# Softmax denominators of a cross-attention kernel: TensorE sums two running sums, VectorE leaves out their last addition

### Which function is being tuned?

```python
xq = _ada_ln(x_q, t_vec, Wss_q, bss_q)
xkv = _ada_ln(x_kv, t_vec, Wss_kv, bss_kv)
q = (xq @ Wq + bq).reshape(B, Lq, nh, dh)
kv = (xkv @ Wkv + bkv).reshape(B, Lkv, 2, nh, dh)
k = kv[:, :, 0]
v = kv[:, :, 1]
scores = jnp.einsum('bqhd,bkhd->bhqk', q, k) / jnp.sqrt(jnp.float32(dh))
attn = jax.nn.softmax(scores, axis=-1)
out = jnp.einsum('bhqk,bkhd->bqhd', attn, v).reshape(B, Lq, H)
return x_q + (out @ Wp + bp)
```

### What does the change do?

In every unit but the last, VectorE no longer adds its two running sums. TensorE multiplies both by ones and accumulates them in the same PSUM columns: eight instructions in place of four for each half. The second running sum gets a second buffer, so that units take turns with it too; it lies in the arena at part 12, a buffer of the first stage, hence the one wait of unit 1 on the stores of that stage. The semaphore p_added now counts 23 additions for a unit and 24 for the last, and all waits on it go by the new count.

```diff
--- before.py
+++ after.py
@@ -139,7 +139,8 @@
 
             pt = [part(i).rearrange("p (h q) -> p h q", h=HG) for i in range(PR)]
             acc = [part(5 + i).rearrange("p (h q) -> p h q", h=HG) for i in range(2)]
-            acc2 = part(7).rearrange("p (h q) -> p h q", h=HG)
+            odd = [part(i).rearrange("p (h q) -> p h q", h=HG) for i in (7, 12)]
+            acc2 = odd[0]
             on = part(8).rearrange("p (g q) -> p g q", g=NG)
             r_b = part(9).rearrange("p (g q) -> p g q", g=NG)
             xy = part(10).rearrange("p (j f) -> p j f", j=TPB)
@@ -279,6 +280,14 @@
             def add_of(t):
                 return max(t - 1, 1) if t < 2 or t > 3 else 2
 
+            def apart(u):
+
+                return u < UNITS - 1
+
+            def added(u):
+
+                return sum(ADDS - apart(v) for v in range(u))
+
             def items(u):
                 return 2 * NT * u
 
@@ -1072,11 +1081,13 @@
                     def denominators(u, of, half):
                         if half == 0:
                             free(("l", of))
-                            pe.wait_ge(p_added, ADDS * (of + 1))
-                        for h in range(HG):
-                            mm = nc.tensor.matmul(bank[rows_of(h), side_bank(u), halves_of(half)], ones[:, :],
-                                                  acc[of % 2][:, h, halves_of(half)], start=True, stop=True,
-                                                  skip_group_check=True)
+                            pe.wait_ge(p_added, added(of + 1))
+                        sums = (acc[of % 2], odd[of % 2]) if apart(of) else (acc[of % 2],)
+                        for a in sums:
+                            for h in range(HG):
+                                mm = nc.tensor.matmul(bank[rows_of(h), side_bank(u), halves_of(half)], ones[:, :],
+                                                      a[:, h, halves_of(half)], start=(a is sums[0]), stop=(a is sums[-1]),
+                                                      skip_group_check=True)
                         if half == 1:
                             mm.then_inc(job_done, 1)
 
@@ -1180,7 +1191,7 @@
                     for j in range(2):
                         last_output(j, range(NG - 1))
                     free(("l", UNITS - 1))
-                    pe.wait_ge(p_added, ADDS * UNITS)
+                    pe.wait_ge(p_added, added(UNITS))
                     pe.wait_ge(consts, 9)
                     for h in range(HG):
                         nc.tensor.matmul(bank[rows_of(h), side_bank(UNITS), :], ones[:, :], acc[(UNITS - 1) % 2][:, h, :],
@@ -1272,9 +1283,9 @@
                         if NT * u + t - PR >= 0:
                             act.wait_ge(pv_done, NT * u + t - PR + 1)
                             if t < PR:
-                                act.wait_ge(p_added, ADDS * (u - 1) + add_of(t + NT - PR))
+                                act.wait_ge(p_added, added(u - 1) + add_of(t + NT - PR))
                             else:
-                                act.wait_ge(p_added, ADDS * u + add_of(t - PR))
+                                act.wait_ge(p_added, added(u) + add_of(t - PR))
                         for pair in range(2):
                             n = items(u) + 2 * t + pair
                             first = 2 * (n % RING)
@@ -1551,18 +1562,20 @@
 
                     for u in range(UNITS):
                         b, g = divmod(u, NG)
-                        sums = (acc[u % 2], acc2)
+                        sums = (acc[u % 2], odd[u % 2])
                         for t in [1] + list(range(3, NT)):
                             k = add_of(t)
                             dve.wait_ge(e_done, items(u) + 2 * t + 2)
                             if k == 1 and u >= 2:
 
                                 dve.wait_ge(job_done, JOB["l", u - 2] + 1)
-                            if k == 2 and u > 0:
-
-                                dve.wait_ge(p_added, ADDS * u)
+                            if k == 2 and u == 1:
+
+                                dve.wait_ge(v_out[0], 16 * ((KB + 1) // 2 + HG))
+                            if k == 2 and u >= 2:
+                                dve.wait_ge(p_added, added(u - 1))
                             if k > 2:
-                                dve.wait_ge(p_added, ADDS * u + k - 2)
+                                dve.wait_ge(p_added, added(u) + k - 2)
                             a = sums[(k - 1) % 2]
                             nc.vector.tensor_tensor(a[:, :, :], (pt[t - 1] if k <= 2 else a)[:, :, :], pt[t % PR][:, :, :],
                                                     ALU.add).then_inc(p_added, 1)
@@ -1570,9 +1583,10 @@
                                 first_side(b, t)
                             else:
                                 later_side(b, g, t)
-                        dve.wait_ge(p_added, ADDS * u + ADDS - 1)
-                        nc.vector.tensor_tensor(sums[0][:, :, :], sums[0][:, :, :], acc2[:, :, :], ALU.add
-                                                ).then_inc(p_added, 1)
+                        if not apart(u):
+                            dve.wait_ge(p_added, added(u) + ADDS - 1)
+                            nc.vector.tensor_tensor(sums[0][:, :, :], sums[0][:, :, :], sums[1][:, :, :], ALU.add
+                                                    ).then_inc(p_added, 1)
 
                     last = NB - 1
                     dve.wait_ge(job_taken, JOB["l", UNITS - 1] + 1)
```

### What did one profiled run look like?

The page is one execution under the profiler, slowest core; times in us unless marked ns, Lnnn a source line. Parts: engine busy times, 40 slices in busy tenths (PEclk is TensorE's granted clock), DMA queues, the critical chain, the costliest instruction groups (busy, mean ns, idle before and its releaser), DMA issues.

```text
span 2189.9 us, 56660 instructions
## 1 busy us (share of the span) xinstructions
PE 2162.7 (99%) x25402; PEld 627.7 (29%) x25402; DVE 1895.0 (87%) x1098; ACT 1820.4 (83%) x1908; POOL 29.7 (1%) x29
## 2 busy tenths in 40 slices
PE   7999999999999999999999999999999999999998
PEld 3444322222222222222222222222222222222222
DVE  2321799989999899999999999989999999989998
ACT  1212899999999999999999899999999999999995
POOL 0000000000000000000000000000000000000000
PEclk9999999999999999999999999999999999999999
DMA  7322322223222422223222422223222322232211
GB/s 283 116 96 91 118 62 61 60 68 118 66 65 71 116 64 62 71 66 115 70 64 67 116 71 60 67 75 117 60 72 59 109 64 67 60 99 88 66 44 41
DMA packets 171445, 180.91 MB, mean 83 GB/s; under 512 B 14006, under 2 KB 117182, under 8 KB 171196
## 3 DMA queue, kind: packets, MB, share of 16 engines
q1 hardware_dynamic: 169612, 176.70, 27.0%
q10 hardware_dynamic: 1584, 0.53, 0.1%
HBM read 146.27 MB, written 30.92 MB: 81 GB/s over the span
## 4 chain that ended last, share of the span: by engine, by line
PE 97%; DMA 1%; DVE 1%; issue 0%; ACT 0%; SPq 0%; POOL 0%; DVEq 0%
PE bank L1024 39%; PE bank L1036 36%; PE bank L942 5%; PE bank L1112 4%; PE bank L1066 4%; PE bank L953 4%; PE bank L1048 1%; PE bank L1077 1%; PE bank L922 1%; DMA arena<-l_recip 1%; PE bank L1174 1%; PE bank L1088 1%; DMA arena<-in_ctx_dram 0%; DMA l_recip<-r_blk 0%; PE bank L1098 0%
## 5 line engine op out<-in xcount | busy, mean ns | idle before, releaser
L1282 ACT ACTIVATE arena<-bank,shift 128x1024 f32<-128x1024 f32 x1600 | 1692.2, 1113 | 162.2 <-PE bank L1024 154.5
L1567 DVE TENSOR_TENSOR arena<-arena 128x2048 f32<-128x2048 f32 x736 | 1669.7, 2289 | 110.4 <-ACT arena L1282 98.0
L1024 PE MATMUL bank<-qs,ks 32*64 32x512 f32 x12800 | 922.1, 613 | 1.1 <-ACT arena L1246 0.7
L1036 PE MATMUL bank<-arena,vg 128*32 128x512 f32 x6400 | 852.3, 605 | 1.3 <-ACT arena L1282 1.3
L1036 PEld LDWEIGHTS bank<-arena,vg 128*32 128x32 f32 x6400 | 125.9, 108 | 650.6 <-ACT arena L1282 649.0
L1024 PEld LDWEIGHTS bank<-qs,ks 32*64 32x64 f32 x12800 | 206.7, 129 | 346.8 <-ACT arena L1282 204.0
L1112 PE MATMUL bank<-wp,arena 128*32 128x168 f32 (+2 forms) x2464 | 153.6, 321 | 1.6 <-DVE arena L1496 1.6
L1066 PE MATMUL bank<-xt,wq 128*32 128x256 f32 x1792 | 137.7, 379 | 0.0
L1112 PEld LDWEIGHTS bank<-wp,arena 128*32 128x32 f32 x2464 | 80.0, 110 | 186.5 <-issue 170.0
L1433 DVE TENSOR_TENSOR arena<-bank,bv_b 128x512 f32<-128x512 f32 x25 | 17.3, 691 | 127.2 <-PE bank L953 127.1
L1246 ACT ACTIVATE arena<-bank,bk_c 128x512 f32<-128x512 f32 (+1 forms) x28 | 18.0, 642 | 130.8 <-PE bank L942 130.8
(11 more groups left out here) (90 smaller groups left out, 430.3 us busy)
## 6 DMA issues: line engine op xcount, KB each, us to landing
ks<-k_full SPq DMA_DIRECT2D x160, 320.0 KB, 3.1
vg<-v_full SPq DMA_DIRECT2D x160, 320.0 KB, 3.7
xin<-in_x_dram SPq DMA_DIRECT2D x9, 1024.0 KB, 9.9
q_full<-qs SPq DMA_DIRECT2D x32, 256.0 KB, 2.1
out_dram<-arena SPq DMA_DIRECT2D x32, 256.0 KB, 2.1
arena<-l_recip SPq DMA_DIRECT2D x28, 256.0 KB, 5.8
arena<-in_x_dram SPq DMA_DIRECT2D x7, 1024.0 KB, 10.2
arena<-in_ctx_dram SPq DMA_DIRECT2D x6, 1024.0 KB, 7.9
```

What stands on the lines that cost most here:

```text
L1024: mm = nc.tensor.matmul(bank[out, 2 * (i % RING) + h % 2, :], ks[rows_of(h), keys], qs[rows_of(h), g, :], start=True, stop=True)
L1036: mm = nc.tensor.matmul(bank[rows_of(h), o_bank(u), :], vg[:, t, rows_of(h)], pt[t % PR][:, h, :], start=(t == 0), stop=False, skip_group_ ...
L1282: nc.scalar.activation(pt[t % PR][:, 2 * pair:2 * pair + 2, :], bank[:, first:first + 2, :], ACT.Exp, scale=SCALE, bias=shift[:, g:g + 1]) ...
L1567: nc.vector.tensor_tensor(a[:, :, :], (pt[t - 1] if k <= 2 else a)[:, :, :], pt[t % PR][:, :, :], ALU.add).then_inc(p_added, 1)
```

### How fast was the old version?

| | |
|---|---|
| time, median of 3 runs | 2190.83 us (2189.48 to 2191.17) |
| the profiled execution's own time | 2191.92 us |
| its span in the trace | 2189.9 us |
| TensorE busy (PE) | 2162.7 us, 99% |
| VectorE busy (DVE) | 1895.0 us, 87% |
| ScalarE busy (ACT) | 1820.4 us, 83% |
| mean granted TensorE clock | 0.998 |

### What happened to the run time?

The changed kernel is slower, by 26.35 us, or 1.2%.

The account below looks back on a forecast made before the run. The prediction took TensorE to bound the attention, with 97% of the chain of waits. It summed 2190.8 + 26.7 for added pieces - 3 for what comes back = 2214.5 us, range 2205 to 2221 us.

Parts of the forecast that it names:

- main term: TensorE, two steps of each of 31 units: 62 added pieces of 256 columns at 0.43 us add 26.7 us.
- That TensorE bounds the attention: Attention: TensorE holds 97% of the chain of waits, VectorE 1%; almost nobody waits for the 71 us taken off VectorE.
- The price of a piece: TensorE's steps: 2.47 us with one 256-column piece, about 2.04 us of own work without, so about 0.43 us each.
- Something comes back: First block's ring takes in part of the new pieces; VectorE, less behind, frees buffers and gives results earlier: 3 us together.
- The other side that I named: VectorE's backlog in blocks' first units and the last unit sets the pace through ScalarE's buffers: about 2170 us; faster, chance 0.05.

### Why was the prediction right in its main term and wrong in what comes back?

A piece is four float32 products of 256 columns on TensorE, for half of a unit's denominators. A unit distance is the time from ScalarE's copy of one unit's output to its copy of the next; it is called plain where it doesn't reach over the first unit of a block. The distances in microseconds, by what each kernel does (TensorE's pieces for the denominators of a unit, VectorE's additions at its end):

| kernel | pieces, additions | sum of 24 plain distances | sum of 7 over a block's first unit | median time |
|---|---|---|---|---|
| before | 2, 1 | 1433.97 | 443.60 | 2190.15 |
| VectorE's addition left out alone | 2, 0 | 1433.95 | 445.10 | 2190.24 |
| one addition more | 2, 2 | 1433.98 | 444.05 | 2191.27 |
| TensorE's added pieces alone | 4, 1 | 1453.57 | 451.26 | 2218.05 |
| the change | 4, 0 | 1453.58 | 452.26 | 2216.5 |

**The main cause** is TensorE's added work, at its full price. The change made the kernel 26.35 us slower (2190.15 to 2216.5 us); TensorE's added products alone, with VectorE's last addition kept, gave 2218.05 us, and VectorE's relief alone 2190.24 us. VectorE's half of the change didn't soften TensorE's by an amount that these runs can tell: the kernel with its addition kept lies 1.5 us above the changed one, and its own runs spread over 3.9 us. The plain distances of the two agree to 0.01 us. (The kernels with a single half, and the one with an addition more, had their own runs of the kernel before beside them, 2190.53 us.)

**That TensorE bounds the attention**, and that nearly nobody waits for VectorE, was right. TensorE held 97% of the chain of waits before, VectorE 1%. VectorE, at 87% busy, looked close to it, but three loads of it (the last additions left out, there as before, and made twice), 71 us apart each, gave the same pace to a few hundredths of a microsecond in 1434. A TensorE that the profile shows as 99% busy proves little by itself, since steps without side work took 2.21 us there with 2.04 us of work in them. The Trainium skill, "Perfetto Trace Analysis", section "Identifying the Most-Contended Engine", warns that matmul busy time is not a good measure of how near TensorE is to its limit. This case agrees: it was 99% in both kernels, and the distances between the starts of the scores' products, which come once in each step, told the price.

**The price of a piece** was right: the prediction took 0.43 us, the difference of a step with a piece and TensorE's own work in a step without, and 26.7 us for 62. The busy time of the products with ones rose by 26.8 us, a step that holds them grew from 2.47 to 2.90 us, and a plain unit by 0.82 us on the mean, 0.83 to 0.85 in most.

**The step that failed** is "Something comes back", my 3 us from slack in the first block, where the ring of score banks was to take in part of the new work, and from a VectorE less behind. Neither came. In the first block I had reasoned from steps without side work, which cost 2.21 us with 2.04 us of work, but the new pieces went into steps 4 and 5, which already held a piece and stood at 2.47 us with nothing idle on TensorE; units 2 and 3 grew by 0.83 us like most others. A further kernel moved the second sum's pieces of that block to steps 6 and 7, which hold no side work. There the two cost 0.50 us together instead of 0.85: 0.43 us in the first step, which took 2.04 us before, and 0.07 in the second, which took 2.40. So the slack exists, in other steps than those that the change uses. In such steps ScalarE is nearly full too: in two such steps of the kernel before (425.05 to 429.47 us) its four exponentials took 4.16 of the 4.42 us. From VectorE next to nothing could come, since ScalarE waited for its running sums 1.2 us in the 1400 us from 600 to 2000: leaving its addition out by itself moved the time by 0.3 us, within an interval of 0.1% either way. Without this term the sum is 2190.2 + 26.7 = 2216.9 us, beside 2216.5 measured. That it comes so close is in part luck: the 31 unit distances grew by 28.3 us, more than the 26.7 us of the pieces, and against that the kernel before lost 3.0 us ahead of the attention which the kernel after didn't lose (both in the profiled executions, and both told under what stays open).

**The other side that I named**, a VectorE backlog that really sets the pace through ScalarE's buffers (2170 us), is ruled out by the kernel with the addition left out alone (2190.24 us), and more strongly by the one with a second addition (2191.27 us). Its 2170 us didn't follow from its own terms either: 2.29 - 0.86 us won in each of 31 units would be 44 us, and 21 us is less than half of that.

**What stays open** is small. The 7 distances over a block's first unit grew by 8.7 us, where 7 x 0.83 makes 5.8. Three of them, over the first units of the second, seventh and eighth blocks, grew by 2.27, 1.58 and 1.71 us, and in these three the load of the reciprocals went out later behind its store in the kernel after than in the one before (3.51 against 1.89 us, 2.75 against 1.91, 2.44 against 1.89; the last section). The cause of that delay is open. The sum of the 7 varies among the profiles by itself, from 443.6 to 445.1 us in the three kernels with two pieces.

The other part lies ahead of the attention. The first copy of a unit's output starts at 286.01 us in the kernel after and at 289.01 in the one before. Eight products of the first stage show most of the difference. Kernel before, then kernel after:

```profile
22.34 5.37 PE L942 MATMUL bank<-arena 128*128 128x512 f32 x8 [1.22 <-ACT arena L1229]
```

```profile
21.03 3.67 PE L951 MATMUL bank<-arena 128*128 128x512 f32 x8 [1.22 <-ACT arena L1240]
```

They took 5.37 us in the one and 3.67 in the other. TensorE's granted clock was 0.50 from 23 to 25 us in the kernel before, the lower of its two levels (1.2 and not 2.4 GHz), and 1.00 from 14 to 32 us in the kernel after. In both TensorE had begun to work at 13.2 to 13.5 us and had sat idle for 1.2 us right before these products. Ahead of them 32 other products took 3.06 us before and 1.93 after, though the granted clock was 1.00 there in both. Of the six profiles the four whose granted clock from 20 to 25 us was below 1 (0.67 to 0.76) start the first copy at 288.5 to 289.0 us, the two with 1.00 at 286.0 and 286.6 us. Kernels with two pieces and with four are in both sets, so the change doesn't explain it; what sets it off is open. In this pair of profiles it hides 3.0 us of what the attention lost. The kernel with TensorE's added pieces alone, whose first copy starts at 288.97 us, nearly as before, has a span 26.8 us over that of the kernel before.

### What carries over to other kernels?

Taking work off an engine that nobody waits for was worth nothing here, though it was busy for 87% of the time: ask first who waits for it, not how busy it is, and then what the receiver has free. Price the receiver's added work by the distance between starts of a fixed instruction, with and without one such piece, and take that distance from the very steps where the work will land: here a piece cost 0.43 us in a step that had one, and 0.25 us on the mean of two steps that had none. With five buffers between ScalarE and VectorE, a VectorE busy for 97% of a long stretch did not slow this kernel. And look where a difference of two profiles lies before you put all of it down to the change: here 3.0 us of it arose in the first stage, which the change doesn't touch.

### What did the runs show of the hardware that I had not expected?

The reciprocals of the denominators go through memory: a store, then a broadcast load that waits for it, and TensorE's output products wait for the quotient. From the issue of the store to that of the load it takes 1.89 to 1.91 us in 27 of the 48 cases of six profiles, but up to 3.66 us in the others. The kernel before, in the second block, queue and VectorE:

```profile
493.10 0.60 SPq L732 DMA_DIRECT2D l_recip<-r_blk  x1
...
494.99 1.76 SPq L742 DMA_DIRECT2D arena<-l_recip  x4
...
503.81 2.29 DVE L1496 TENSOR_TENSOR arena<-o_all,arena 128x2048 f32<-128x2048 f32 x1 [1.05 <-ACT xt L1309]
```

The kernel after, the same block, with TensorE's first output product:

```profile
493.30 0.60 SPq L741 DMA_DIRECT2D l_recip<-r_blk  x1
...
496.81 1.76 SPq L751 DMA_DIRECT2D arena<-l_recip  x4
...
505.94 2.29 DVE L1507 TENSOR_TENSOR arena<-o_all,arena 128x2048 f32<-128x2048 f32 x1 [2.97 <-DMA arena<-l_recip]
...
508.33 0.64 PE L1123 MATMUL bank<-wp,arena 128*32 128x256 f32 x8 [1.20 <-issue]
```

3.51 us instead of 1.89, VectorE idle for 2.97 us and TensorE for 1.20, and the distance over this unit is 65.51 us where the 63.24 us of before and 0.83 us for the two added pieces would be 64.07. It isn't chance alone: in this block all three kernels with four pieces for a unit's denominators show 3.3 to 3.6 us, and all three with two pieces 1.9, while in the fifth block all six lie between 3.0 and 3.7 us. The Trainium skill, "DMA: Bandwidth & Descriptors", section "Latency and other measured facts", puts the fixed cost of a DMA at about 2 us. The 1.89 us agree with it, the 3.66 us are more. The load on the core's own DMA engines between store and load doesn't tell them apart: their mean busy share was at most 0.23 in each microsecond from 493 to 497 in the kernel after, and at most 0.15 from 493 to 495 in the kernel before. What delays the load stays open.
